# Table look-up by ScalarE masks and predicated copies, half of the softmax reciprocals spread by DMA, and packed feed-forward remainders in a two-layer transformer kernel

## The chip, the cores and the metric

The kernel runs on one core of a Trainium2 chip, in one launch. The metric is the device time of one execution in microseconds (us); three executions of the kernel before are given, with their median. The engines are called PE (TensorE), DVE (VectorE), ACT (ScalarE), POOL (GpSimd) and SP (SyncE, which here only issues transfers). Each engine runs its own instructions in order and waits on semaphores for the others.

## The reference

Two layers work on 1024 tokens of width 256. Only the first layer and one product of the second are touched by the change.

```python
xn = layernorm(x)
x = x + attention0(xn) + ffn0(xn)
#  attention0: 16 query heads and 4 key/value heads of 128, causal, over all 1024 tokens
#              softmax(q k^T / sqrt(128)) v, then the product with wo
#  ffn0:       gate, up = xn @ lut[gate_idx].T, xn @ lut[up_idx].T      # 688 wide
#              (silu(gate) * up) @ lut[down_idx].T                      # lut has 16 entries
xn = layernorm(x)
x = x + attention1(xn) + ffn1(xn)
#  ffn1:       (sigmoid(xn @ shared_gate.T) * (xn @ shared_up.T)) @ shared_down.T   # 176 wide
#              + the two best of 8 experts
```

The weights of `ffn0` arrive as integer indices from 0 to 15, and the kernel must turn them into numbers by the table `lut`.

## The kernel before, in words

Float32 products are made of three matmuls: every operand is split into a large part (`...h`, written by a copy on ACT) and a small part (`...l`, the difference, on DVE), and large x large, large x small and small x large are added up in PSUM.

**The first attention** runs in four groups (`g` 0 to 3), one key/value head with its four query heads each. Its order is written out by hand as a string of words: `EVEN` for groups 0 and 2, `ODD` for 1 and 3. Every engine walks through the same string and does its own part of each word, so the string fixes the order on all engines at once. With `u` for a block of 128 queries and `j` for a block of 128 keys:

- `Suh`: scores of query block u, heads from h (PE). `Muh`: their minimum of the negated scores (DVE, tile `nmin`). `Euh`: the exponentials (ACT, `prob`), with their sums in `ssum`.
- `Ru`: reciprocals of the sums (DVE, `rsum`).
- `Tuj`: four 128 x 128 transposes of a block of probabilities into one of two PSUM banks (PE), then the large part `pth` (ACT) and the small part `ptl` (DVE). Where j is above u, the word has another meaning: the reciprocals are transposed, so that they lie along the row on all partitions, and ACT copies them to `rbc`.
- `Vuj`: three matmuls of 512 columns that add values times probabilities (PE). With u = j, DVE also multiplies the sum by `rbc` into `on`, which POOL splits into `oh` and `ol`.
- `Ou`: output projection, twelve matmuls of 256 columns (PE), and its addition to `acc` (DVE).
- `N`, `P`: chunks of the value projection and of the next group's query and key projections. In the last group, P0, P2, P4 and P6 become `W0` to `W3`: the large part `w0h` (ACT) and small part `w0l` (DVE) of a piece of the looked-up weights.
- `L`: one step of the table look-up (DVE alone), 32 in each group. A step compares 576 columns of the indices with one value (`hit`, line 1115), then adds `hit` times the table's entry to the weights `w0` (the trace calls this tile `w`, line 1124). In the first step of a group DVE also converts the indices from integers to bf16 (`idxb`, line 1120).

**The first feed-forward stage** begins behind the last group. The 688 columns make five tiles of 128 and one of 48; gate and up have a tile of 128 weight columns each for all six, so the last of them is mostly padding. PE waits for the first four pieces of `w0l` before the first tile, and before the third tile for the product of the first one (`hid`). The shared expert of layer two is built alike, with tiles of 128 and 48 of its 176 columns.

**SP** issues the transfers in program order: for each next group `wq_st`, `wo_st` and `idx_st`, each as soon as its staging tile is free.

Of the kernel before, what the change touches and what calls it, by code (L numbers as in the profile page):

```python
# [12 lines left out]
I32 = mybir.dt.int32  # L13
U32 = mybir.dt.uint32
# [3 lines left out]
P = 128  # L18
# [14 lines left out]
ENTRIES = BLOCKS + TT  # L33
# [4 lines left out]
WCOLS = IT0 * P * KT  # L38
PIECE = 3 * WCOLS // G

# [47 lines left out]
M00 L S00  # L88
E00 L R0 S10
M10 N0 E10 E20 M20 M22 S20  # L90
T01 T00 N1 R1 S22
S30
T10 E22 V00 N2 R2 T12 V10 T11 T20 M30 N3 M32 S32
E30 T21 V11 E32 T23 O0 T22 M40 M41 S40
S41
T30 E40 V20 L V21 V22 R3 L T31 T32 E41 M42 M43 O1 E42 L L M50 E43 S42
S43
T34 T33 L V30 S50
V31 V32 R4 T40 M51 S51
V33 L T41 T42 O2 V40 E50 L E51 T43 S52  # L100
M52 S53
M53 V41 T45 T44 O3 V42 V43 E52 E53 L L T50 M60 S60
V44 L T51 T52 E60 S61
M61 R5 V50 T53 E61 V51 V52 S62
L L L M62 M63 T54 L L S63
E62 E63 T56 O4 V53 M70 T55 S70
V54 T60 E70 S71
M71 V55 T61 E71 L T62 S72
M72 T63 V60 V61 L O5 T64 R6 L T65 M73 V62 S73
V63 V64 V65 E72 L T67 L L T66 E73 P0 P1 T70 L V66 P2 R7 T71 T72 P3 P4 T73 V70 V71 T74 L  # L110
V72 V73 T75 T76 O6 L L L L P5 T78 T77 V74 V75 L P6 V76 V77 L P7 P8 P9 O7 L
"""
ODD = """
E00 S00
M00 M10 L R0 S10
S20
L E10 R1 M20 T01 T00 E20 S22
M22 T10 E22 V00 L R2 T12 S30
V10 M30 T11 E30 M32 S32
T20 T21 V11 E32 R3 S40  # L120
T23 M40 T22 M41 O0 T30 S41
V20 V21 T31 V22 E40 E41 L T32 O1 S42
S43
V30 V31 M42 E42 L M43 L T34 T33 S50
L V32 E43 M50 T40 T41 V33 S51
E50 E51 M51 L R4 T42 S52
M52 T43 L O2 V40 E52 M53 V41 S53
L T45 V42 T44 S60
V43 L E53 T50 M60 T51 S61
V44 M61 T52 R5 O3 V50 V51 E60 S62  # L130
E61 V52 L L M62 T53 M63 E62 S63
E63 L O4 T54 V53 L T56 L M70 S70
# [8 lines left out]
def attention_steps(text):  # L141
# [5 lines left out]
    steps, look_ups = [], itertools.count()  # L147
    for word in text.split():
        steps.append((word[0], next(look_ups)) if word == "L" else (word[0], *map(int, word[1:])))
# [1747 lines left out]
```

## Time and profile before

| | |
|---|---|
| median of 3 runs | 742.59 us (740.41 to 742.76) |
| the profiled execution | 742.41 us, of which its span is 740.7 us |
| mean granted clock of PE | 0.995 |
| PE busy | 690.4 us, 93% of the span |
| DVE busy | 583.5 us, 79% |
| ACT busy | 377.5 us, 51% |
| POOL busy | 209.2 us, 28% |
| the first attention's groups | 28 to 444 us of the span |

Busy time is time in which an engine has an instruction at work. Times in rows are counted from the start of the span. A profiled duration of a pipelined instruction is longer than the step from its start to the next one's start; where a sum is made of many such instructions, the step counts.

### The profile page before, as it was taken

The numbers are of one execution on the slowest core, as the hardware profiler recorded it, in microseconds if no ns is written. First come the engines' busy times: TensorE is split into PE (matmuls) and PEld (weight loads), VectorE is DVE, ScalarE is ACT, GpSimd is POOL, SyncE is SP. The second block draws the span as 40 slices with busy tenths as digits, with TensorE's granted clock in tenths as the row PEclk, the third lists the DMA queues.
The fourth block names the chain that finished last, engine by engine and source line by source line (L and its number), as shares of the span: only waits on it lengthen the run. The fifth ranks groups of instructions, "written<-read, shape, count | busy, mean of one in ns | idle before, by whom it ended". The sixth has DMA issues, their size and how long they took to land. (4 is left out here: it accounts for less than half of the span.)

```text
span 740.7 us, 11661 instructions
## 1 busy us (share of the span) xinstructions
PE 690.4 (93%) x4316; PEld 505.9 (68%) x4320; DVE 583.5 (79%) x1086; ACT 377.5 (51%) x795; POOL 209.2 (28%) x232
## 2 busy tenths in 40 slices
PE   7999999899999899999899979999987989899896
PEld 4888878788888788888788757888754443333225
DVE  7669998889998689998899996459677968778403
ACT  2565554455553555553755534346531455566673
POOL 6124111362312133212321113817135711111120
PEclk9999999999999999999999999999999999999999
DMA  5200010100010100000000004400979200000001
GB/s 199 79 1 1 1 37 2 60 2 0 3 35 1 61 1 1 1 1 1 1 1 1 0 1 120 109 0 35 204 172 227 48 3 1 3 3 1 2 1 58
DMA packets 14104, 27.36 MB, mean 37 GB/s; under 512 B 1832, under 2 KB 6952, under 8 KB 13920
## 3 DMA queue, kind: packets, MB, share of 16 engines
q1 hardware_dynamic: 13616, 24.25, 12.5%
q0 software_dynamic: 432, 2.36, 1.5%
q8 instruction: 35, 0.57, 0.3%
q14 instruction: 21, 0.17, 0.1%
HBM read 24.66 MB, written 4.21 MB: 39 GB/s over the span
## 5 line engine op out<-in xcount | busy, mean ns | idle before, releaser
L930 ACT ACTIVATE pth<-ps 128x512 fp32r<-128x512 f32 x144 | 82.8, 597 | 90.8 <-PE ps L1532 69.9
L916 ACT ACTIVATE prob<-ps,nmin 128x128 f32<-128x128 f32 (+7 forms) x128 | 94.0, 742 | 47.9 <-DVE nmin L1165 47.4
L739 POOL CAST oh<-on 128x512 fp32r<-128x512 f32 x32 | 27.3, 854 | 312.5 <-DVE on L1185 312.5
L1124 DVE SCALAR_TENSOR_TENSOR w<-hit,lut_sb,w 128x576 f32<-128x576 bf16 x128 | 110.1, 860 | 1.5
L1302 DVE TENSOR_REDUCE low<-ps 128x1 f32<-128x512 f32 (+3 forms) x192 | 95.8, 550 | 19.0 <-PE ps L1415 18.8
L1176 DVE TENSOR_TENSOR ptl<-ps,pth 128x512 fp32r<-128x512 f32 x144 | 95.7, 682 | 15.2 <-ACT pth L930 15.0
L1039 ACT ACTIVATE pt<-ps 128x512 f32<-128x512 f32 (+3 forms) x192 | 81.4, 497 | 43.1 <-PE ps L1415 42.2
L1165 DVE TENSOR_REDUCE nmin<-ps 128x1 f32<-128x640 f32 (+6 forms) x88 | 88.8, 1018 | 11.7 <-PE ps L1415 11.4
L1532 PE MATMUL ps<-ident,prob 128*128 128x128 f32 x576 | 81.7, 274 | 2.6 <-DVE ptl L1176 2.3
L1532 PEld LDWEIGHTS ps<-ident,prob 128*128 128x128 f32 x576 | 66.2, 140 | 14.4 <-DVE ptl L1176 6.9
L1415 PE MATMUL ps<-qs,ks 99*128 99x512 bf16 (+3 forms) x192 | 58.7, 336 | 10.5 <-DMA qs<-rows 6.2
L1415 PE MATMUL ps<-pth,vh 128*128 128x512 f32 x144 | 64.2, 446 | 3.9 <-DVE ptl L1176 2.4
L1415 PE MATMUL ps<-kh,qh 128*128 128x512 f32 (+4 forms) x192 | 62.6, 380 | 2.0 <-ACT prob L916 1.9
L1415 PE MATMUL ps<-ks,qs 96*128 96x512 bf16 (+3 forms) x192 | 57.5, 328 | 5.3 <-DVE low L1302 4.9
L1415 PE MATMUL ps<-ptl,vh 128*128 128x512 f32 x144 | 57.0, 396 | 0.0
L1415 PE MATMUL ps<-pth,vl 128*128 128x512 f32 x144 | 56.8, 394 | 0.0
L1415 PEld LDWEIGHTS ps<-qs,ks 99*128 99x128 bf16 x192 | 17.4, 97 | 57.3 <-ACT pt L1039 35.0
L1415 PE MATMUL ps<-kh,ql 128*128 128x512 f32 (+4 forms) x192 | 55.4, 343 | 0.0
L1415 PE MATMUL ps<-kl,qh 128*128 128x512 f32 (+4 forms) x192 | 55.3, 342 | 0.0
L1415 PE MATMUL ps<-maskb,identb 128*128 128x128 bf16 (+2 forms) x236 | 53.5, 229 | 0.0
L836 POOL TENSOR_SCALAR_AFFINE_SELECT pt<-pt 128x512 f32<-128x512 f32 x32 | 20.3, 634 | 115.0 <-ACT pt L1039 114.9
L1115 DVE TENSOR_SCALAR hit<-idxb 128x576 bf16<-128x576 bf16 x128 | 45.9, 359 | 0.1
(219 smaller groups left out, 1567.7 us busy)
## 6 DMA issues: line engine op xcount, KB each, us to landing
qs<-scratch SPq DMA_DIRECT2D x24, 128.0 KB, 8.8
ks<-scratch SPq DMA_DIRECT2D x24, 128.0 KB, 10.0
wq_st<-wqk SPq DMA_DIRECT2D x4, 640.0 KB, 4.3
idx_st<-idx SPq DMA_DIRECT2D x4, 576.0 KB, 4.9
wo_st<-wo SPq DMA_DIRECT2D x4, 512.0 KB, 3.3
share<-shares SPq DMA_DIRECT2D x4, 512.0 KB, 6.8
acc<-x SPq DMA_DIRECT2D x2, 512.0 KB, 4.4
w_st<-w SPq DMA_DIRECT2D x1, 1024.0 KB, 6.2
```

What stands on the lines that cost most here:

```text
L739: pool.tensor_copy(oh[:, u % 2, :], on[:]).then_inc(osplit, 1)
L836: pool.affine_select(out=slots, in_=slots, compare_op=ALU.is_ge, fill=0.0, base=0, pattern=[[0, HG], [1, P]], channel_multiplier=-1).then_ ...
L916: ins = act.activation(probabilities(i, h), unit_scores(i, h0)[:, k, :, :], ACT.Exp, scale=-1.0, bias=nmin[:, i % 2, h:h + 1], accum_out=s ...
L930: act.activation(pth[:, b % PT_RING, :], src, ACT.Copy).then_inc(tr_h, 1)
L1039: act.activation(pt1[:, n % PT1_RING, 0:q1 - q0], ps[:, n % AHEAD, 0:q1 - q0], ACT.Exp, scale=-1.0).then_inc(b_e, 1)
L1115: dve.tensor_scalar(hit[:, n % 2, :], idxb[:, cols], float(n // 2), None, ALU.is_equal).then_inc(s_piece, 1)
L1124: dve.scalar_tensor_tensor(out=piece, in0=hit[:, half, :], scalar=lut_sb[:, j:j + 1], in1=piece, op0=ALU.mult, op1=ALU.add).then_inc(s_pie ...
L1165: dve.tensor_reduce(nmin[:, i % 2, h:h + n], unit_scores(i, h), AX_XY, ALU.min).then_inc(nm, 1)
L1176: dve.tensor_tensor(ptl[:, b % PT_RING, :], ps[:, T_BANK + ENTRY_NO[key] % 2, :], f32(pth[:, b % PT_RING, :]), ALU.subtract).then_inc(tr_l, 1)
L1302: dve.tensor_reduce(dst, ps[:, bank:bank + -(-width // BANK), :].rearrange("p b n -> p (b n)")[:, 0:width], AX_X, ALU.min).then_inc(a_min, 1)
L1415: return pe.matmul(out_, l, r, start=first, stop=last, skip_group_check=True, **kw)
L1532: ins = pe.transpose(o, src, ident[:])
```

## The change

The parts of the change, in the order of the diff:

- Both order strings are new. They have two new words: `I`, which begins a group's look-up, and `B`, which makes a mask.
- The look-up is built differently. At `I`, ACT converts the indices and fills the group's part of `w0` with the table's entry 0. At `B`, ACT makes a mask by Relu of (index + 1 - j), which is above zero for indices from j on; three masks are in turn. At `L`, DVE copies entry j over the weights where the mask isn't zero. There are 30 masks and 30 copies in a group, each 544 columns wide.
- The reciprocals of query blocks 4 to 7 (`BY_DMA = 4`) are no longer transposed by PE and copied by ACT. SP writes `rsum` (16 bytes a partition) to memory, waits, and reads it back to all partitions into `rbc`, which now has two buffers. 16 of 32 blocks go that way.
- The last 48 columns of gate and of up share one tile of weights, gate in rows 0 to 47 and up in rows 64 to 111 of the product, in both feed-forward stages. The zeroing of `w0` by POOL is gone.

```diff
-ENTRIES = BLOCKS + TT
+BY_DMA = 4
+ENTRIES = BLOCKS + BY_DMA
...
-WCOLS = IT0 * P * KT
-PIECE = 3 * WCOLS // G
+GATE_UP = KT * (2 * IT0 - 1) * P
+W0_COLS = GATE_UP + IT0 * D
+PIECE = W0_COLS // G
+UP_AT = P // 2
+MASKS = 3
+LOOK_UPS = 2 * (LUT - 1)
...
 EVEN = """
-M00 L S00
-E00 L R0 S10
-M10 N0 E10 E20 M20 M22 S20
+I S00 M00 M10 E00 R0 S10 N0 E10 S20
+M20 T01 T00 R1 N1 E20 M22 T10 S22
...
+            def spread_sums(g):
+
+                for u in range(BY_DMA, TT):
+                    k, odd = spread_no(g, u), u % 2
+                    if k > 1:
+                        sp.wait_ge(r_in[odd], 16 * (k - 1))
+                    sp.wait_ge(rc, g * TT + u + 1)
+                    sp.dma_start(sums[odd], rsum[:, u % 2, :]).then_inc(r_out[odd], 16)
+                    sp.wait_ge(r_out[odd], 16 * k)
+                    sp.wait_ge(onorm, g * TT + u - 1)
+                    sp.dma_start(rbc[:, odd, :], sums[odd:odd + 1].rearrange("a q h -> a (q h)").broadcast_to([P, P * HG])
+                                 ).then_inc(r_in[odd], 16)
+
...
+            def first_entry(g):
+
+                act.wait_ge(s_idx, (g + 1) * 16)
+                if g > 0:
+                    act.wait_ge(s_mask, g * LOOK_UPS)
+                act.activation(idxb[:], idx_st[:], ACT.Copy).then_inc(s_idxb, 1)
+                act.wait_ge(s_idxb, g + 1)
+                act.wait_ge(s_lut, 16)
+                act.wait_ge(s_below, 2)
+                act.activation(w0[:, g * PIECE:(g + 1) * PIECE], idxb[:], ACT.Identity, scale=0.0,
+                               bias=lut_sb[:, 0:1]).then_inc(s_first, 1)
+
+            def index_mask(g, n):
+
+                if g * LOOK_UPS + n >= MASKS:
+                    act.wait_ge(s_piece, g * LOOK_UPS + n + 1 - MASKS)
+                j, cols = 1 + n // 2, slice(n % 2 * (PIECE // 2), (n % 2 + 1) * (PIECE // 2))
+                act.activation(from_on[:, n % MASKS, :], idxb[:, cols], ACT.Relu,
+                               bias=below[:, j:j + 1]).then_inc(s_mask, 1)
...
-                dve.wait_ge(s_piece, g * (4 * LUT) + 2 * n + 1)
-                dve.scalar_tensor_tensor(out=piece, in0=hit[:, half, :], scalar=lut_sb[:, j:j + 1], in1=piece,
-                                         op0=ALU.mult, op1=ALU.add).then_inc(s_piece, 1)
-                if n + 1 < 2 * LUT:
-                    compare(n + 1)
+                dve.wait_ge(s_mask, g * LOOK_UPS + n + 1)
+                if j == 1:
+                    dve.wait_ge(s_first, g + 1)
+                else:
+                    dve.wait_ge(s_piece, g * LOOK_UPS + n - 1)
+                dve.copy_predicated(piece, from_on[:, n % MASKS, :].bitcast(I16),
+                                    lut_sb[:, j:j + 1].broadcast_to([P, PIECE // 2])).then_inc(s_piece, 1)
...
-                        dve.wait_ge(tr_r, n + 1)
+                        if u < BY_DMA:
+                            dve.wait_ge(tr_r, g * BY_DMA + u + 1)
+                        else:
+                            dve.wait_ge(r_in[u % 2], 16 * spread_no(g, u))
...
-                    for which in range(2):
+                    for which in range(2 if it < IT0 - 1 else 1):
                         o = ps[:, 2 * (n % 2) + which, :]
...
-                    for which in range(2):
+                    for which in range(2 - it):
```

The diff shows how the strings begin; what they make of an engine's program is read from the order of its instructions, at three places.

**The start of an EVEN group on DVE** (it serves groups 0 and 2). `nmin` is the minimum, `vl` the small part of the values. Before, from the first minimum on:

```order
L1165 TENSOR_REDUCE nmin<-ps 128x4
L1120 CAST idxb<-idx_st 128x1152
L1115 TENSOR_SCALAR hit<-idxb 128x576
L1124 SCALAR_TENSOR_TENSOR w_65<-hit,lut_sb,w_65 128x576
L1115 TENSOR_SCALAR hit<-idxb 128x576
L1124 SCALAR_TENSOR_TENSOR w_65<-hit,lut_sb,w_65 128x576
L1115 TENSOR_SCALAR hit<-idxb 128x576
L1171 RECIPROCAL rsum<-ssum 128x4
L1165 TENSOR_REDUCE nmin<-ps 128x4
L1139 TENSOR_TENSOR vl<-ps,vh 128x512
```

The same place on DVE in the changed kernel:

```order
L1216 TENSOR_REDUCE nmin<-ps 128x4 x2
L1222 RECIPROCAL rsum<-ssum 128x4
L1190 TENSOR_TENSOR vl<-ps,vh 128x512
L1216 TENSOR_REDUCE nmin<-ps 128x2
L1227 TENSOR_TENSOR ptl<-ps,pth 128x512
```

And ACT there in the changed kernel, behind the last projection's copy `qh`:

```order
L923 ACTIVATE qh<-ps 128x512 x4
L935 ACTIVATE idxb<-idx_st 128x1088
L939 ACTIVATE w_67<-idxb,lut_sb 128x1088
L974 ACT_TABLE_LOAD
L974 ACTIVATE prob,ssum<-ps,nmin 128x128 x4
```

The conversion has moved from DVE to ACT, ahead of the first exponentials, and nothing of the look-up stands between the first minimum and the reciprocals any more.

**The end of the last group on DVE**, from the last three probability blocks' small parts to the first product of the feed-forward stage (`hid`). Before:

```order
L1176 TENSOR_TENSOR ptl<-ps,pth 128x512 x2
L1124 SCALAR_TENSOR_TENSOR w_65<-hit,lut_sb,w_65 128x576
L1115 TENSOR_SCALAR hit<-idxb 128x576
L1176 TENSOR_TENSOR ptl<-ps,pth 128x512
L1151 TENSOR_TENSOR w0l<-w_65,w0h 128x768
L1185 TENSOR_TENSOR on<-ps,rbc 128x512
L1124 SCALAR_TENSOR_TENSOR w_65<-hit,lut_sb,w_65 128x576
L1115 TENSOR_SCALAR hit<-idxb 128x576
L1124 SCALAR_TENSOR_TENSOR w_65<-hit,lut_sb,w_65 128x576
L1151 TENSOR_TENSOR w0l<-w_65,w0h 128x768 x2
L1224 TENSOR_TENSOR hid_101<-ps,act_100 128x512 x2
```

In the changed kernel:

```order
L1227 TENSOR_TENSOR ptl<-ps,pth 128x512 x2
L1202 TENSOR_TENSOR w0l<-w_67,w0h 128x704
L1177 COPY_PREDICATED w_67<-from_on,lut_sb 128x544
L1227 TENSOR_TENSOR ptl<-ps,pth 128x512 x2
L1251 TENSOR_TENSOR acc<-ps,acc 128x256
L1243 TENSOR_TENSOR on<-ps,rbc 128x512
L1177 COPY_PREDICATED w_67<-from_on,lut_sb 128x544 x3
L1202 TENSOR_TENSOR w0l<-w_67,w0h 128x704
L1177 COPY_PREDICATED w_67<-from_on,lut_sb 128x544 x2
L1202 TENSOR_TENSOR w0l<-w_67,w0h 128x768 x2
L1285 TENSOR_TENSOR hid_103<-ps,act_102 128x512 x2
```

The fourth piece of `w0l`, for which PE waits before the feed-forward stage, stood ahead of the last `on`; now it stands behind it and behind three copies.

**SP's queue** while the groups run. Before, the transfers for group 1 and the first for group 2:

```order
L626 DMA wq_st<-wqk 128x1280
L629 DMA wv_st<-wv 128x512
L631 DMA wo_st<-wo 128x1024
L633 DMA idx_st<-idx 128x1152
L626 DMA wq_st<-wqk 128x1280
```

In the changed kernel:

```order
L656 DMA wq_st<-wqk 128x1280
L659 DMA wv_st<-wv 128x512
L661 DMA wo_st<-wo 128x1024
L663 DMA idx_st<-idx 128x1088
L647 DMA sums<-rsum 128x4
L650 DMA rbc<-sums 128x512
L647 DMA sums<-rsum 128x4
L650 DMA rbc<-sums 128x512
```

Four such pairs now stand in each group, ahead of the weights of the group after the next.

## Rows read from the trace of the kernel before

**Rows 1.** Windows: stretch, length, busy time by engine, granted clock, DMA share, GB/s.
```profile
28.00:140.00 112.00, 110.23 (x689) 92.40 (x687) 98.07 (x165) 58.87 (x131) 27.59 (x28) 1.00 0.04 12
140.00:148.00 8.00, 6.20 (x40) 4.97 (x41) 7.70 (x14) 6.30 (x23) 0.53 (x1) 1.00 0.41 139
148.00:244.00 96.00, 96.00 (x592) 81.18 (x591) 88.84 (x147) 49.34 (x100) 29.02 (x30) 1.00 0.03 10
244.00:252.00 8.00, 5.84 (x32) 5.02 (x32) 4.21 (x9) 4.51 (x15) 0.00 (x0) 0.79 0.32 116
252.00:348.00 96.00, 95.10 (x575) 78.82 (x574) 86.98 (x147) 48.86 (x98) 24.32 (x26) 1.00 0.00 1
348.00:356.00 8.00, 6.03 (x47) 5.30 (x45) 6.39 (x11) 3.96 (x17) 3.80 (x2) 1.00 0.01 3
356.00:420.00 64.00, 63.87 (x408) 53.98 (x409) 59.67 (x99) 37.30 (x78) 12.44 (x12) 1.00 0.00 1
420.00:444.00 24.00, 16.90 (x98) 12.69 (x96) 23.37 (x41) 10.76 (x18) 1.88 (x2) 1.00 0.00 1
```
**Rows 2.** DVE's groups of instructions in the stretch 420 to 444.
```profile
L1124 DVE SCALAR_TENSOR_TENSOR w<-hit,lut_sb,w 128x576 f32<-128x576 bf16 x11 | 9.6, 870 | 0.1
L1151 DVE TENSOR_TENSOR w0l<-w,w0h 128x768 fp32r<-128x768 f32 x4 | 3.8, 953 | 0.0
```
**Rows 3.** Timeline of PE near 125: start, duration, instruction.
```profile
125.23 0.60 PE L1532 MATMUL ps<-ident,rsum 128*128 128x128 f32 x4
125.66 0.60 PE L1532 MATMUL ps<-ident,prob 128*128 128x128 f32 x4
...
130.68 0.40 PE L1415 MATMUL ps<-xh,wq_h 128*128 128x512 f32 x1
...
132.08 0.39 PE L1415 MATMUL ps<-xh,wq_h 128*128 128x512 f32 x1
```
**Rows 4.** Timeline of PE where groups 1 and 2 begin.
```profile
143.29 0.40 PE L1532 MATMUL ps<-ident,rsum 128*128 128x128 f32 x2 [1.22 <-DVE rsum L1171]
245.65 0.62 PE L1532 MATMUL ps<-ident,rsum 128*128 128x128 f32 x4 [1.51 <-DVE rsum L1171]
247.36 0.36 PE L1415 MATMUL ps<-wv_h,xh 128*128 128x256 f32 x1 [0.65 <-DVE vl L1139]
```
**Rows 5.** Timeline of DVE where group 2 begins.
```profile
240.57 2.35 DVE L1120 CAST idxb<-idx_st 128x1152 bf16<-128x1152 int32 x1
```
**Rows 6.** Windows: one microsecond behind that wait.
```profile
249.00:250.00 1.00, 1.00 (x6) 1.00 (x6) 0.00 (x0) 1.00 (x5) 0.00 (x0) 0.50 0.00 0
```
**Rows 7.** Timeline of DVE near 127: two look-up steps.
```profile
126.52 0.82 DVE L1124 SCALAR_TENSOR_TENSOR w<-hit,lut_sb,w 128x576 f32<-128x576 bf16 x1
127.25 0.30 DVE L1115 TENSOR_SCALAR hit<-idxb 128x576 bf16<-128x576 bf16 x1
127.59 0.82 DVE L1124 SCALAR_TENSOR_TENSOR w<-hit,lut_sb,w 128x576 f32<-128x576 bf16 x1
```
**Rows 8.** Timeline of ACT: one exponential and what follows it.
```profile
48.17 0.69 ACT L916 ACTIVATE prob<-ps,nmin 128x512 f32<-128x512 f32 x1 [0.61 <-DVE nmin L1165]
48.75 0.19 ACT L916 ACTIVATION_READ_ACCUMULATOR prob<-ps,nmin 128x1 f32 x1
```
**Rows 9.** Timeline of PE where the feed-forward stage begins, its first and third tile.
```profile
444.04 0.50 PE L1415 MATMUL ps<-xh,w0h 128*128 128x512 f32 x1
452.28 0.50 PE L1415 MATMUL ps<-xh,w0h 128*128 128x512 f32 x1 [0.93 <-DVE hid L1224]
```
**Rows 10.** Timeline of SP's queue behind the shared expert's first product.
```profile
545.35 0.33 SPq L665 DMA_DIRECT2D shares<-combt  x1
548.82 1.63 SPq L671 DMA_DIRECT2D share<-shares  x2
```
**Rows 11.** DMA issues: count, KB each, median us to landing.
```profile
out<-acc SPq DMA_DIRECT2D x4, 256.0 KB, 2.2
rt_st<-router SPq DMA_DIRECT2D x1, 8.0 KB, 1.6
```

More of the change, by code:

```diff
@@ L112 @@
 """
 ODD = """
[L114 to L132, printed above, removed]
@@ L138 @@
 """
 def attention_steps(text):
-    steps, look_ups = [], itertools.count()
+    steps, count = [], {"L": itertools.count(), "B": itertools.count()}
     for word in text.split():
-        steps.append((word[0], next(look_ups)) if word == "L" else (word[0], *map(int, word[1:])))
-    assert next(look_ups) == 2 * LUT
+        steps.append((word, next(count[word])) if word in count else (word[0], *map(int, word[1:])))
+    assert next(count["L"]) == next(count["B"]) == LOOK_UPS
     return steps
@@ L224, in two_layers @@
         iota_i = keep.tile("iota_i", [P, TT, E], I32)
+        below_i = keep.tile("below_i", [P, LUT], I32)
+        below = keep.tile("below", [P, LUT], F32)
         lut_sb = keep.tile("lut_sb", [P, LUT], F32)
@@ L231, in two_layers @@
         looked = Region(keep.at)
-        w0 = looked.tile("w0", [P, 3 * WCOLS], F32)
+        w0 = looked.tile("w0", [P, W0_COLS], F32)
         parted = Region(keep.at)
@@ L260, in two_layers @@
         ptl = ra.tile("ptl", [P, PT_RING, BANK], F32R)
-        rbc = ra.tile("rbc", [P, BANK], F32)
+        rbc = ra.tile("rbc", [P, 2, BANK], F32)
         on = ra.tile("on", [P, BANK], F32)
@@ L276, in two_layers @@
         assert rm.at - rest_at >= 4 * T * SIZE[F32]
-        w0h = rm.tile("w0h", [P, 3 * WCOLS], F32R)
-        w0l = rm.tile("w0l", [P, 3 * WCOLS], F32R)
+        w0h = rm.tile("w0h", [P, W0_COLS], F32R)
+        w0l = rm.tile("w0l", [P, W0_COLS], F32R)
         rl = Region(rm.at)
@@ L350, in two_layers @@
         sc, nm, ex, rc = sem("sc"), sem("nm"), sem("ex"), sem("rc")
+        r_out, r_in = [[sem(f"r_{way}{odd}") for odd in range(2)] for way in ("out", "in")]
         tr, tr_h, tr_l, tr_r = sem("tr"), sem("tr_h"), sem("tr_l"), sem("tr_r")
@@ L379, in two_layers, with spread_no @@
         block = ctx.enter_context(nc.Block())
+        sums = nc.dram_tensor("sums", (2, P, HG), F32, kind="Internal").ap()
+        SPREAD = [(g, u) for g in range(G) for u in range(BY_DMA, TT)]
+        def spread_no(g, u):
+            odd = u % 2
+            return sum(1 for a, b in SPREAD if b % 2 == odd and (a, b) <= (g, u))
         shares = nc.dram_tensor("shares", (E, T), BF16, kind="Internal").ap()
@@ L1520, in turn_block @@
                     else:
-                        pe.wait_ge(tr_r, before * TT + old[0] + 1)
+                        pe.wait_ge(tr_r, before * BY_DMA + old[0] + 1)
                 if is_block(key):
@@ L1856, in pad, with packed @@
         return np.pad(w, ((0, 0), (0, n - w.shape[1])))
-    inner = IT0 * P
-    gate_up = [tiles(pad(a["L0_ffn_" + n].T, inner)).reshape(P, WCOLS) for n in ("gate_idx", "up_idx")]
-    down = tiles(pad(a["L0_ffn_down_idx"], inner).T).reshape(P, WCOLS)
+    def packed(gate, up, inner):
+        full = inner // P * P
+        last = np.concatenate([pad(gate[:, full:], UP_AT), pad(up[:, full:], P - UP_AT)], axis=1)
+        return np.concatenate([gate[:, :full], last], axis=1), up[:, :full]
+    gate_up = [tiles(w).reshape(P, -1)
+               for w in packed(a["L0_ffn_gate_idx"].T, a["L0_ffn_up_idx"].T, INTER0)]
+    down = tiles(pad(a["L0_ffn_down_idx"], IT0 * P).T).reshape(P, IT0 * D)
     idx0 = np.concatenate([*gate_up, down], axis=1).reshape(P, G, PIECE).transpose(1, 0, 2)
```

137 lines of the change are left out of this document (81 added, 56 removed).

## The prediction

> **What bounds the kernel now.** I read the page's busy times first, which the table above has: PE is busy 93% of the span, DVE 79%, ACT 51%. So PE sets the time, and the question is what the change takes off PE and what PE waits for. The windows over the first attention show where it waits [rows 1]. The reader is to see eight stretches, 416 us, with 400.2 us of PE busy: in 148 to 244 it never rests, and the idle 15.8 us lie in a few places. At the starts of groups 1, 2 and 3 it is 1.8, 2.2 and 2.0 us; in the last 24 us it is 7.1 us, while DVE is busy for 23.37 of the 24. DVE adds up to 375 us in the eight stretches, ACT to 220. The end of the last group is the only place where DVE is the bound.
>
> **What the change takes off PE.** Everything here is in steps from one instruction's start to the next one's.
> - Sixteen blocks of reciprocals are no longer transposed. Four such transposes take 0.43 us [rows 3], so 16 x 0.43 = 6.9 us. PE is the bound around them, so I count it whole.
> - Six matmuls of 512 columns take 1.40 us [rows 3], 0.233 us each. The first feed-forward stage loses six in each half, 12 x 0.233 = 2.8 us; PE has no wait behind the third tile there that would swallow it.
> - The shared expert loses 12 as well, again 2.8 us. Behind it the expert shares go out by SP at 545.35 and must land before they are read back at 548.82 [rows 10]. These 3.5 us are 1.9 more than the 1.6 us of a transfer of 8 KB [rows 11]: it queues behind the stack transfers, which don't come earlier by PE's gain. So between 0.9 (all of the 1.9 grows by it) and 2.8 us remains; I take 1.8.
>
> Sum: 11.5 us.
>
> **What the look-up costs, engine by engine.** Two steps of the old look-up start 1.07 us apart [rows 7], so 128 of them stand for 137 us of DVE. The new ones are 120 predicated copies of 544 columns. No row shows such an instruction. From below I bound it by the comparison, 0.30 us for 576 columns; the nearest row is the old multiply-add with 576 columns of the same tiles, 0.73 to the next start [rows 7]; from above by twice that row, some 1.3 us. For 544 columns I take 0.68, since it writes the same float32 tile. That is 82 us, and DVE falls from 375 to about 315, with the four index conversions gone too.
>
> ACT takes up 120 masks. An exponential of 512 columns with its bias from a tile goes on to the next after 0.58 us [rows 8]; for 544 I take 0.61, 73 us together (bounds 0.5 and 0.75). At each `I` it makes two passes over 1088 columns, at most 2.5 us by that row; I take 2.1, since what an instruction costs beside its columns counts once, four times 8.4 us. It loses 16 copies of `rbc`, about 8 us. ACT comes to 293 of some 400 us. No engine but PE is full then.
>
> A rule weighs against this: the Trainium skill, ScalarE: Activation LUTs, in its rules for kernel authors, says to put `relu` on VectorE and not on ScalarE, since VectorE is up to three times faster in bf16. By that page's cost of an ACTIVATE with a bias operand (280 ns and 0.833 ns a column, 93 ns of overlap) a mask would be 0.64 us, an estimate, and the 73 us would be 77. The sum is the same by both, for ACT's time isn't in it; the rule's other consequence is the last rival below.
>
> **What this gives back of PE's waits.**
> - Start of group 2: DVE converts the indices for 2.35 us [rows 5] before it comes to the reciprocals, and PE waits 1.51 us for those and then 0.65 us for `vl` [rows 4]. Behind that the granted clock is 0.50 for about 3.3 us, of which one microsecond is shown [rows 6]; at half speed 1.65 us of work are lost. In the new order nothing of the look-up stands between the minimum and the reciprocals on DVE. The conversion goes to ACT, which sits idle there until the first minimum comes. I take all of it: 1.51 + 0.65 + 1.65 = 3.8 us.
> - Starts of groups 1 and 3: a look-up stands before the reciprocals there too, and PE waits 1.22 us at group 1 [rows 4]. The scores' own chain stays. I take 1.0 each, 2.0 us.
> - Start of group 0: ACT now makes its two passes (2.1 us) before its exponentials. That delays PE by some 0.8 us, and its wait for the values, of 0.7 us, goes. Nothing.
> - Last 24 us: 11 look-up steps (11.8 us) and four `w0l` of 0.95 us stand on DVE [rows 2]. Counting in the new order gives eight copies (5.4 us) and three `w0l` before the last `on`: 7 us less on DVE, where PE idles 7.1 us. Behind this stands a chain, transposes, `pth`, `ptl`, values, with only two PSUM banks, so not all comes back. I take 4.0 (bounds 1 and 7).
>
> Sum: 9.8 us.
>
> **What it adds.** PE starts the feed-forward stage at 444.04 and its third tile at 452.28, 8.24 us later [rows 9]. It hardly waited for the fourth `w0l`. Now that piece comes after `on` (0.69), three copies (2.0) and itself (0.8): 3.5 us of waiting, then 24 matmuls (5.6) and the last output projection (1.4), 10.5 us. That is 2.3 us more. What was late next, ACT's table load and the first `hid`, is then on time. And masks on ACT will sometimes stand in front of a `pth`: bounds are 0 and 2.8 us, the idle time that all of DVE's look-ups left on PE outside the places above (15.8 less 1.8, 2.2, 2.0 and 7.1, all in rows 1). I take 1.5.
>
> The DMA round trip I cost at nothing. A transfer of 8 KB lands after 1.6 us and one of 256 KB after 2.2 [rows 11]; with two issues and a longer way back it is 5 to 7 us. Between the reciprocals and their use in the new order, PE has some 10 us of work in groups 0 and 2 for block 4, and more for the rest; the least is block 7 in the last group, with four transposed blocks, five value blocks and an output projection, about 6.6 us, plus waits. It is the cover that is thinnest. In its own sentence: the Trainium skill, DMA: Bandwidth & Descriptors, Anatomy of one DMA, gives about 2.0 us fixed for each transfer, so 4 us for the trip before any bytes; the trace agrees in size with its 1.6 and 2.2.
>
> **The sum.** The profiled execution took 742.41 us, the median is 742.59, so one stands for the other. 742.4 - 11.5 - 9.8 + 2.3 + 1.5 = 724.9; I say **725**, and 720 to 730 for this case.
>
> **Rivals.**
> - *PE's waits vanish almost wholly.* The other bounds of the tail (3 more), of the masks (1.5) and of the shared expert (1) give 719.5. For it speaks 148 to 244, where PE doesn't idle though DVE was busy for 88.84 of the 96 us. Against: the chain through two banks.
> - *ACT becomes what DVE was.* Masks hold up `pth` in the tail, where nine masks and three weight copies join ten `pth`, and at the groups' starts: the 9.8 us fall to 2 or 3. 732 to 734.
> - *The DMA trip is too long.* If it is 11 us rather than 7, DVE stands at `on` and PE a little later, in four places by 2 to 4 us: 731 to 737.
> - *The copy runs at half the rate*, 1.3 us: 156 us of DVE, more than before. The starts of groups still win, the tail doesn't: 731.
> - *Slower: masks in front of the exponentials and `pth` all over.* PE has only one transposed block in advance, so a mask of 0.61 us in the wrong place is PE's wait. All 120 are 73 us. The change is slower by over 0.3% from 744.7 on, which is 21 us of exposed masks, with the 1.5 counted: 0.29 of them. At one half it is 760. This is what the rule on `relu` above would bring, a slower engine for the same work. For it: ACT's part of each block is serial with PE. Against: ACT idles for almost half of these stretches and still has a quarter free.
>
> **How the numbers follow.** Chances: the forecast 0.54, waits vanish 0.12, ACT late 0.15, DMA 0.07, half rate 0.03, slower 0.06, and 0.03 that these add up to no change. 0.3% (2.2 us) is about what a measurement of this kernel can tell from no change. So faster 0.91, the same 0.03, slower 0.06. The range takes in the first rival and reaches into the DMA's: 718 to 737, with about 0.1 outside on the slow side and little on the other.
>
> **What the changed profile would show.** PE's reciprocals transposed 64 times, not 128. A `COPY_PREDICATED` mean near 0.75 us long with a step near 0.68, and Relu near 0.7. DVE near 78% of the attention's time, ACT near 73%. No clock of 0.50 where group 2 begins. Idle PE of about 3 us in the last group's end, and about 3.5 between the last values and the first feed-forward tile. Wrong it would be if DVE waits for `rbc`'s transfer, if PE's waits for `pth` or `prob` grow beyond a few us, if that 3.5 us wait drags the clock down, or if the steps of the copies come out above 0.9.

## The result, and the profile after

The changed kernel took **724.97 us** (median of 4, 723.06 to 727.82) beside 742.67 us before (median of 4, 740.41 to 746.14). The ratio is 0.9764, 95% interval 0.973 to 0.9797. The profiled execution took 724.73 us, its span 723.0. The forecast of 725 was met, but partly by luck: misses of opposite sign cancelled. Some executions of a kernel take over 1.5% longer than its fastest; medians below are over all executions, and ratios leave those out.

The page's busy times after the change:

```profile
PE 677.5 (94%) x4228; PEld 497.6 (69%) x4232; DVE 544.1 (75%) x946; ACT 454.9 (63%) x907; POOL 205.9 (28%) x233
```

The same windows as [rows 1], moved with the groups, then the wait before the feed-forward stage, two stretches of layer two, and the four groups together (length, PE, PEld, DVE, ACT and POOL busy, granted clock, DMA):

```profile
28.00:132.00 104.00, 103.05 (x643) 87.86 (x642) 84.80 (x126) 77.44 (x153) 23.60 (x26) 1.00 0.08 23
132.00:140.00 8.00, 7.08 (x54) 6.09 (x53) 5.11 (x9) 6.98 (x22) 3.79 (x2) 1.00 0.30 105
140.00:230.00 90.00, 90.00 (x543) 75.53 (x542) 80.18 (x114) 66.41 (x126) 26.41 (x28) 1.00 0.08 23
230.00:238.00 8.00, 8.00 (x68) 7.56 (x67) 5.93 (x10) 6.25 (x20) 3.88 (x2) 1.00 0.27 83
...
333.00:341.00 8.00, 7.08 (x53) 5.96 (x51) 5.11 (x9) 6.98 (x22) 3.79 (x2) 1.00 0.00 0
...
398.00:422.00 24.00, 20.05 (x111) 16.34 (x109) 19.67 (x30) 17.52 (x29) 2.68 (x2) 0.93 0.04 12
422.00:432.00 10.00, 4.80 (x15) 3.87 (x16) 8.30 (x9) 4.67 (x6) 2.67 (x2) 0.83 0.01 2
...
611.00:615.00 4.00, 4.00 (x18) 1.05 (x16) 2.44 (x4) 0.78 (x3) 0.00 (x0) 0.57 0.00 0
...
675.00:690.00 15.00, 12.13 (x52) 3.16 (x52) 1.36 (x4) 7.42 (x17) 1.27 (x2) 0.66 0.01 3
28.00:421.60 393.60, 387.07 (x2407) 328.34 (x2405) 332.55 (x484) 295.35 (x586) 99.89 (x100) 1.00 0.08 22
```

PE idles 6.5 us in the 393.6 us of the four groups, where it idled 15.8 of 416. The waits of [rows 4] at the group starts are gone; 0.9 us is left at groups 1 and 3, where ACT's first `prob` is late, and nothing at group 2. The clock of 0.50 of [rows 6] is gone too. In exchange there are new places with a low clock: 0.93 in the last group's end, 0.83 behind it, and 0.57 in 611 to 615 and 0.66 in 675 to 690, where the code is the same as before. Each is a mixture of full clock (2.4 GHz) and half clock (1.2 GHz), here a granted clock of 0.5.

PE where the feed-forward stage begins (start, duration, instruction, wait); it answers to [rows 9]:

```profile
421.39 0.40 PE L1476 MATMUL ps<-pth,vl 128*128 128x512 f32 x1
427.20 0.80 PE L1476 MATMUL ps<-xh,w0h 128*128 128x512 f32 x1 [5.41 <-DVE w0l L1202]
427.79 0.63 PE L1476 MATMUL ps<-xl,w0h 128*128 128x512 f32 x1
...
430.33 0.39 PE L1476 MATMUL ps<-xl,w0h 128*128 128x512 f32 x1
...
435.72 0.40 PE L1476 MATMUL ps<-xh,w0h 128*128 128x512 f32 x1
```

DVE before and during that wait, with POOL's two instructions in the same microseconds:

```profile
420.15 0.42 DVE L1251 TENSOR_TENSOR acc<-ps,acc 128x256 f32<-128x256 f32 x1
421.88 1.05 DVE L1243 TENSOR_TENSOR on<-ps,rbc 128x512 f32<-128x512 f32 x1 [1.31 <-issue]
422.85 3.52 DVE L1177 COPY_PREDICATED w<-from_on,lut_sb 128x544 f32<-128x544 int16 x3
426.27 0.87 DVE L1202 TENSOR_TENSOR w0l<-w,w0h 128x704 fp32r<-128x704 f32 x1
```
```profile
423.00 1.04 POOL L773 CAST oh<-on 128x512 fp32r<-128x512 f32 x1 [13.51 <-DVE on L1243]
424.12 1.63 POOL L775 TENSOR_TENSOR ol<-on,oh 128x512 fp32r<-128x512 f32 x1
```

The first matmuls come 0.43 to 0.59 us apart and not 0.233, for some 3 us: half clock. The three copies stand 1.14 us apart while POOL works. The groups of the new operations:

```profile
L1177 DVE COPY_PREDICATED w<-from_on,lut_sb 128x544 f32<-128x544 int16 x120 | 101.2, 881 | 0.1
L947 ACT ACTIVATE from_on<-idxb,below 128x544 bf16<-128x544 bf16 x120 | 84.9, 744 | 3.8 <-DVE w L1177 3.7
L1243 DVE TENSOR_TENSOR on<-ps,rbc 128x512 f32<-128x512 f32 x16 | 17.2, 1074 | 3.9 <-PE ps L1476 2.4 <-issue 1.3
L1240 DVE TENSOR_TENSOR on<-ps,rbc 128x512 f32<-128x512 f32 x16 | 10.9, 679 | 0.0
```

Where the gain stood at five places of the two profiled executions:

| place | before | after | moved | forecast |
|---|---|---|---|---|
| last value matmuls | 443.6 | 421.4 | -22.2 | -15.2 |
| third feed-forward tile | 452.28 | 435.72 | -16.6 | -12.9 |
| expert shares go out | 545.35 | 524.56 | -20.8 | -18.5 |
| expert shares read back | 548.82 | 526.58 | -22.2 | -17.5 |
| end of the span | 740.7 | 723.0 | -17.7 | -17.5 |

### The profile page after: what moved, and what is told of

Its sections match the earlier page's. It is cut to its first block, busy times and chain, and to the rows that moved or that the text cites. A ratio compares the mean times of both kernels' runs of the same rounds, so it can differ in the third digit from the quotient of the medians.

```text
span 723.0 us, 11614 instructions
## 1 busy us (share of the span) xinstructions
PE 677.5 (94%) x4228; PEld 497.6 (69%) x4232; DVE 544.1 (75%) x946; ACT 454.9 (63%) x907; POOL 205.9 (28%) x233
## 3 DMA queue, kind: packets, MB, share of 16 engines
q1 hardware_dynamic: 18224, 28.35, 15.8%
## 4 chain that ended last, share of the span: by engine, by line
PE 78%; DVE 10%; ACT 4%; issue 3%; DMA 2%; POOL 2%; SPq 1%; POOLq 0%; DVEq 0%; ACTq 0%
PE ps L1476 67%; PE ps L1593 9%; DVE low L1363 3%; POOL xhid L858 2%; DMA qs<-rows 1%; ACT pt L1099 1%; ACT prob L974 1%; DVE w L1177 1%; DVE xn L1146 1%; DVE stats L1128 1%; DVE xhid L1421 1%; DVE acc L1269 1%; SPq L716 1%; DMA share<-shares 1%; DMA acc<-x 1%
## 5 line engine op out<-in xcount | busy, mean ns | idle before, releaser
L988 ACT ACTIVATE pth<-ps 128x512 fp32r<-128x512 f32 x144 | 84.4, 598 | 59.3 <-PE ps L1593 43.2
L1363 DVE TENSOR_REDUCE low<-ps 128x1 f32<-128x512 f32 (+3 forms) x192 | 96.0, 550 | 20.5 <-PE ps L1476 20.3
L1227 DVE TENSOR_TENSOR ptl<-ps,pth 128x512 fp32r<-128x512 f32 x144 | 96.6, 682 | 16.2 <-ACT pth L988 15.8
L773 POOL CAST oh<-on 128x512 fp32r<-128x512 f32 x32 | 24.2, 757 | 287.6 <-DVE on L1243 180.6
L1216 DVE TENSOR_REDUCE nmin<-ps 128x1 f32<-128x640 f32 (+6 forms) x88 | 89.9, 1021 | 17.7 <-PE ps L1476 16.9
L1177 DVE COPY_PREDICATED w<-from_on,lut_sb 128x544 f32<-128x544 int16 x120 | 101.2, 881 | 0.1
L947 ACT ACTIVATE from_on<-idxb,below 128x544 bf16<-128x544 bf16 x120 | 84.9, 744 | 3.8 <-DVE w L1177 3.7
L1593 PE MATMUL ps<-ident,prob 128*128 128x128 f32 x576 | 83.6, 274 | 3.7 <-DVE ptl L1227 3.7
L1476 PE MATMUL ps<-qs,ks 99*128 99x512 bf16 (+3 forms) x192 | 59.3, 338 | 10.5 <-DMA qs<-rows 6.2
L1476 PEld LDWEIGHTS ps<-qs,ks 99*128 99x128 bf16 x192 | 17.5, 98 | 59.7 <-ACT pt L1099 33.8
L870 POOL TENSOR_SCALAR_AFFINE_SELECT pt<-pt 128x512 f32<-128x512 f32 x32 | 20.3, 634 | 119.3 <-ACT pt L1099 119.2
## 6 DMA issues: line engine op xcount, KB each, us to landing
ks<-scratch SPq DMA_DIRECT2D x24, 128.0 KB, 10.5
```

Of the source, the lines that this page charges most:

```text
L773: pool.tensor_copy(oh[:, u % 2, :], on[:]).then_inc(osplit, 1)
L870: pool.affine_select(out=slots, in_=slots, compare_op=ALU.is_ge, fill=0.0, base=0, pattern=[[0, HG], [1, P]], channel_multiplier=-1).then_ ...
L947: act.activation(from_on[:, n % MASKS, :], idxb[:, cols], ACT.Relu, bias=below[:, j:j + 1]).then_inc(s_mask, 1)
L988: act.activation(pth[:, b % PT_RING, :], src, ACT.Copy).then_inc(tr_h, 1)
L1177: dve.copy_predicated(piece, from_on[:, n % MASKS, :].bitcast(I16), lut_sb[:, j:j + 1].broadcast_to([P, PIECE // 2])).then_inc(s_piece, 1)
L1216: dve.tensor_reduce(nmin[:, i % 2, h:h + n], unit_scores(i, h), AX_XY, ALU.min).then_inc(nm, 1)
```

## The experiments

Three chips were used. Each ratio is to the kernel before on the same chip (medians 742.8 to 743.1 us). "Clock" is the mean granted clock over all runs, "last values" the start of the last value matmul in the profile.

| kernel | median, us | ratio (95%) | clock | last values |
|---|---|---|---|---|
| before | 743.1 | | 0.990 | 443.6 |
| changed, run again | 724.36 | 0.9769 (0.9725 to 0.9813) | 0.984 | 421.3 |
| fourth `w0l` early | 727.57 | 0.9777 (0.9734 to 0.982) | 0.984 | 421.8 |
| PE kept busy in that wait | 722.67 | 0.9724 (0.9685 to 0.9763) | 0.990 | 421.4 |
| masks on DVE | 734.66 | 0.9868 (0.9833 to 0.9903) | 0.983 | 430 |
| old order | 748.85 | 1.0063 (1.0034 to 1.0093) | 0.983 | 451.8 |
| old order, later masks | 730.14 | 0.9864 (0.9822 to 0.9907) | 0.987 | 431.5 |
| remainders not packed | 727.32 | 0.9801 (0.9765 to 0.9837) | 0.988 | 421.4 |
| all sums by PE | 743.6 | 1.0005 (0.998 to 1.0031) | 0.986 | 442.0 |
| all sums by PE, later | 744.08 | 1.002 (0.9995 to 1.0044) | 0.989 | 443.1 |
| filled waits in layer two | 724.87 | 0.9765 (0.9746 to 0.9785) | 0.990 | 421.4 |
| old operations, new order | 788.36 | 1.0603 (1.0573 to 1.0632) | 0.971 | 479.8 |
| end mended | 720.58 | 0.968 (0.9639 to 0.972) | 0.990 | 422.4 |

**The late fourth piece.**

```diff
+    steps.remove(("W", 3))
+    steps.insert(steps.index(("W", 2)) + 1, ("W", 3))
```

> One edit: the fourth piece of the weights' small part is made directly behind the third, ahead of the last product of the sums, so the first feed-forward tile needn't wait for it. Theory A (the late piece costs its wait, and the low clock behind it): the 5.4 us wait falls to about 1, the granted clock stays 1.00 there, and the third tile, then limited by ACT's table load and the first hid, starts 10 to 11 us behind the last values and not 14.1; the time falls by 3 to 5 us, to 720 to 722. Rival B (another thing of the end is late anyway: the remaining copies and weights in front of the first hid on DVE): the wait only moves to the third tile, and the time falls by less than 1.5 us. Rival C (0.88 us more on DVE inside the last group delays the small parts there): no gain at all.

In the last group's order, `W3` now stands directly behind `W2`. The trace is as theory A has it: the first tile follows the last values without a wait, the clock is 1.00, and the third tile starts at 432.50, 3.2 us earlier, limited by `hid`:

```profile
422.04 0.39 PE L1479 MATMUL ps<-xh,w0h 128*128 128x512 f32 x1
...
432.50 0.50 PE L1479 MATMUL ps<-xh,w0h 128*128 128x512 f32 x1 [3.27 <-DVE hid L1288]
```

The time doesn't show it: of six runs two took 722 us, the traced one among them, and four 727 to 729, and the ratio isn't lower than the changed kernel's. What gave it back isn't settled by this run; its lead was 1.6 us when the expert shares went out, and its mean clock was as low.

**The half clock by itself.** `keep_clock(22)`, 22 matmuls whose results nobody reads, ahead of PE's wait for the fourth `w0l`.

> One edit: 22 matmuls of 512 columns whose result is not used are put on PE ahead of its wait for the fourth piece of the weights' small part, so that PE is busy through the 5.4 us. Theory A (the low clock behind the wait costs about 1.5 us by itself): the first tile starts at the same time, the clock is 1.00 behind it, and the third tile comes 1 to 1.5 us earlier: 723 to 724. Rival B (the first tiles are limited by ACT's Silu chain, not by PE's speed): no difference that can be measured. Rival C (a low clock there also triggers what follows): more than 2 us.

The third tile starts at 434.39, 1.3 us earlier, with the first tile where it was (427.24). From the second one on, the matmuls behind the wait are 0.233 apart again:

```profile
421.63 4.92 PE L1476 MATMUL ps<-identb 128*128 128x512 bf16 x22
427.24 0.50 PE L1476 MATMUL ps<-xh,w0h 128*128 128x512 f32 x1 [0.69 <-DVE w0l L1202]
427.58 0.39 PE L1476 MATMUL ps<-xl,w0h 128*128 128x512 f32 x1
427.81 0.40 PE L1476 MATMUL ps<-xh,w0l 128*128 128x512 f32 x1
```

So the low clock there costs 1.3 us. The median is 1.7 to 2.3 us lower than the changed kernel's, but the intervals of the ratios overlap, so the time doesn't choose between the theories.

**Masks on DVE.** A comparison ahead of each copy takes the place of Relu:

```diff
-                    elif st[0] == "B":
-                        index_mask(g, st[1])
...
+                dve.tensor_scalar(from_on[:, n % MASKS, :], idxb[:, cols], float(j), None,
+                                  ALU.is_ge).then_inc(s_mask, 1)
```

> One edit: the 120 masks are made by DVE (a comparison in bf16 at its fast rate, one ahead of each copy), not by ACT's Relu. The Trainium skill, ScalarE: Activation LUTs, rules for kernel authors, says that relu belongs on VectorE. Theory A (DVE has room everywhere but in the last group's end, and ACT's masks hardly stood on the path): masks take about 120 x 0.27 = 32 us more of DVE, ACT loses 85 us; the last group's end gets 2 to 4 us longer, the rest gains nothing: 725 to 731. Rival B (ACT's masks did hold up the probabilities' large parts): the groups get shorter by 1 to 2 us each, and the time falls to 718 to 722.

DVE in the last group's end of that kernel:

```profile
425.66 0.30 DVE L1172 TENSOR_SCALAR from_on<-idxb 128x544 bf16<-128x544 bf16 x1
425.87 0.78 DVE L1188 COPY_PREDICATED w<-from_on,lut_sb 128x544 f32<-128x544 int16 x1
...
432.74 1.35 DVE L1172 TENSOR_SCALAR from_on<-idxb 128x544 bf16<-128x544 bf16 x1
```

A mask costs DVE 0.21 us to the next start, ACT 0.64. The operation is three times faster there, as the Trainium skill, ScalarE: Activation LUTs, rules for kernel authors, says of `relu`; yet the kernel is 1% slower. Theory A is right for the last group alone. The last values come 8.7 us later (in an execution of 739.63 us, above this kernel's median). Of these, 3.0 are the last group, where PE waits 4.7 and 1.2 us for `ptl` behind masks, copies and `w0l`, and 2.8 and 1.0 in the changed kernel. The other 5.7 arose in the groups before it, where theory A took DVE to have room; one wait there is of 2.1 us for `acc`. Rival B's gain isn't there: no group got shorter, and PE waits 3.2 us for `prob`, not less than the 2.7 with ACT's masks.

**The order alone.** The old strings, converted: a mask `B` stands where a look-up stood, with its copy `L` two look-ups later. In the second such run each mask stands one place later, one ahead of its copy.

> The new operations in the old order of steps (the index conversion at the first look-up, each mask where a look-up stood and its copy two look-ups later, no transposes of the reciprocals of blocks 4 to 7). It isolates the newly searched order. Theory A (the order was half of the gain: the starts of groups and the way the blocks interleave): the group starts keep waits of 1 to 2 us for the reciprocals and the minima, and the time is 732 to 738. Rival B (the cheaper operations gave nearly all, and the order followed): within 2 us of 725. Rival C (the old order leaves too little cover for the transfer of the reciprocals, so DVE stands before the sums' product): 740 or more.

> As the run with the old order of steps, but each mask stands one look-up place later, one ahead of its copy, so that ACT doesn't come to a mask before its buffer is free: in the first such run ACT stood 30 us for that, in 24 places. Theory A (it was where I had put the masks that made the old order slow): it falls from 748.9 to 735 or less. Rival B (the old order itself, with its waits for the exponentials at the groups' starts, doesn't suit the new operations): it stays at 744 or more.

The groups of masks on ACT up to the last values, first with early and then with late masks (last columns: idle before them and why):

```profile
L960 ACT ACTIVATE from_on<-idxb,below 128x544 bf16<-128x544 bf16 x120 | 87.7, 746 | 30.1 <-DVE w L1190 30.0
```
```profile
L960 ACT ACTIVATE from_on<-idxb,below 128x544 bf16<-128x544 bf16 x120 | 85.8, 744 | 3.9 <-DVE w L1190 3.9
```

And what PE waited for in the same stretch, with early and then with late masks (total, times, longest):

```profile
PE ps L1489 <- ACT prob L987: 16.3, 9, 2.9
PE ps L1606 <- ACT prob L987: 3.7, 4, 1.1
```
```profile
PE ps L1489 <- ACT prob L987: 7.2, 5, 2.2
PE ps L1606 <- ACT prob L987: 2.8, 4, 1.1
```

The first run was slower than theory A had it, and not by rival C's cause, for DVE waits at most 0.8 us at a product of the sums; in the second, theory A held. With masks too early ACT stands at the semaphore, since all three mask buffers are full, and what queues behind it are the exponentials: the last values come 20.3 us later than with the same instructions one place further on, and the kernel is 0.6% slower than before. Of the 20.3 us, 12 are PE's idle time (25.4 beside 13.3 us); the granted clock is 0.98 in these groups and 1.00 in the other run, which makes the rest. That was my placement, not the old order. With late masks the old order is 5 us slower than the new one in the median. The new operations in the old order move the last values by 12 us (443.6 to 431.5), the new order by another 10; it gives about half of that back behind them, since the old order has its `w0l` in time (the first tile follows at once).

**Old operations, new order.**

> The kernel before with the new order of steps: its own look-up (comparison and multiply-add on DVE, 32 steps, the two extra ones at the group's start and end), all reciprocals transposed by PE, the transposes of blocks 4 to 7 directly behind those of the diagonal block. Theory A (the new order is good only with the new operations, as masks in the wrong place showed; DVE has 1.07 us in each place now and not 0.71): no faster than before, 741 to 750. Rival B (the order is good by itself, worth the 10 us by which the last values come earlier between the old and the new order with the new operations): 732 to 737.

Much slower than either theory: 788 us. PE waits, from 28 to 440 us, for `prob` in four places and for `ptl` in fifteen:

```profile
PE ps L1402 <- ACT prob L903: 16.5, 4, 6.2
PE ps L1519 <- DVE ptl L1163: 15.9, 15, 2.3
```

ACT's `prob` in turn waits 63 us for `nmin`, behind look-up steps of 1.07 us on DVE, and the clock falls to 0.971. The new order isn't better in itself; with the old operations it is worse than the old one. This run undid the look-up and the DMA together; no run undid the look-up alone.

**The reciprocals.** `BY_DMA = 8`, with the transposes of blocks 4 to 7 ahead of those of the diagonal block in the first run (`T45 T44`) and behind them in the second.

> The changed kernel with all 32 blocks of reciprocals transposed by PE and copied by ACT, none by the transfer; everything else stays. Theory A (PE is the bound around the 16 transposes): 16 x 0.43 = 6.9 us more, 731 to 733. Rival B (the transposes fill gaps of PE, above all in the last group's end, where it idles): 3 to 5 us more, 728 to 730. Rival C (the copies of rbc on ACT, about 8 us, hold up probabilities too): more than 8 us, 733 to 736. The product of the sums reads rbc in order again, so that it should take 0.68 us as in blocks 0 to 3 and not 1.07.

> As the run with all reciprocals by PE, but their transposes stand behind those of the diagonal block and not ahead of them. In the first such run the last values came 20.6 us later, of which 6.9 are the transposes and some 9 us waits for the small probability parts. Theory A (the place cost the rest, since only two banks take turns and the diagonal block's large and small parts started one entry later): 731 to 735. Rival B (any further entry in the turn of two banks stalls it, wherever it stands): 740 or more.

Both runs cost 19 us, nearly the whole gain. Every theory of the first was too low; in the second, rival B's 740 or more came out. PE in the first of them:

```profile
103.53 0.60 PE L1593 MATMUL ps<-ident,prob 128*128 128x128 f32 x4
103.97 0.60 PE L1593 MATMUL ps<-ident,rsum 128*128 128x128 f32 x4
105.71 0.66 PE L1593 MATMUL ps<-ident,prob 128*128 128x128 f32 x4 [1.14 <-DVE ptl L1227]
...
191.97 0.60 PE L1593 MATMUL ps<-ident,rsum 128*128 128x128 f32 x4
192.64 0.55 PE L1593 MATMUL ps<-ident,prob 128*128 128x128 f32 x3
```

The waits for `ptl`, to the last values, with the sums by PE and then in the changed kernel:

```profile
PE ps L1593 <- DVE ptl L1227: 12.6, 14, 2.4
```
```profile
PE ps L1593 <- DVE ptl L1227: 3.7, 2, 2.8
```

The transposes share two banks with the probabilities. A block of reciprocals takes a bank for one turn, and the block behind it, as at 105.71, waits for a bank whose `ptl` isn't done. Of the 20.6 us by which the last values come later, 16 x 0.43 = 6.9 are transposes and 8.9 are waits; about 1.6 is clock (0.97 in the last 112 us, 3.4 lost, against 1.7 to 1.8 in the changed kernel). The 3 us left aren't in the waits; steps such as 191.97 to 192.64, 0.67 us where 0.43 is usual and no wait is given, point to where they are. Ahead of the diagonal block or behind it made no difference. That the turn of the banks is the cause is argued from these waits and not separated from a rival: the 16 copies of `rbc` on ACT came back too, and DVE waited 34.7 us for `pth` where it had waited 15.8. Nor does the kernel before, whose order was made for 32 transposes, show such a cost: PE waits 6.8 us for `ptl` there. `on` took 680 ns for all 32 blocks there, as expected.

**The packing.** The matmuls saved are done again, their results unused.

> The changed kernel with the saved matmuls of the two remainders done again, their results unused: six more in each half of the first feed-forward stage, twelve in all, and twelve in the shared expert. Theory A (PE bounds both stages): each set costs 12 x 0.233 = 2.8 us of PE; the first stage gets 2.8 us longer, the shared expert between 1.0 and 2.8 (it lost 1.4 between the two traces), so 728.5 to 730.5 in all. Rival B (ACT's activation and DVE's products of the short tile are the bound there, PE has slack): under 1.5 us together. Rival C (the expert shares' transfer swallows the shared expert's part): 2.8 us, 727.8.

The last first-product matmul starts at 475.2 and not 471.3; 1.1 us of that is there at the first `hid` already (half clock lasted longer), so the stage costs 2.8, as worked out. The shares go out at 529.9 instead of 524.6, 1.4 us more. The median rises by 2.4 to 3.0, a little below the range of theory A, with overlapping intervals.

**The low clock in layer two.** Seven added matmuls ahead of each group's wait for its rows.

> The changed kernel with seven matmuls of 512 columns, results unused, put on PE in the second attention where it waits for a group's transferred rows, three places. Theory A (the stretches of half clock in the second attention follow from PE's idle 1.1 to 1.9 us there, and cost 4 to 7 us where they happen): the stretches behind these places go, and the time falls to 718 to 721 with a smaller spread. Rival B (the stretches come from the thin work of that stage as a whole, and only move): no difference, 724 to 726, with half clock in the windows elsewhere. Rival C (the added matmuls run past the transfer's end): up to 2 us slower.

Inconclusive. The mean clock rose to 0.990, worth 3.6 us over 724, but three fills of 1.68 us are 5.0 us, and the time is the same. The trace is of the slowest of the six executions, 732.59 us. In it PE still idles 1.69 us where it did, 8.5 us behind a fill, so they didn't stand at the waits. Half clock didn't appear in 600 to 660, but it did in the first feed-forward stage and the experts.

**A better version.** The fourth `w0l` early; two copies moved behind the first two `ptl` of block 7; the last five copies and the last two pieces of weights moved behind the first products of the feed-forward stage, whose down product is their first reader.

```diff
+LATE = [("L", n) for n in range(25, 30)] + [("B", n) for n in range(28, 30)]
...
+    return [st for st in steps if st not in LATE]
...
                     if n == 1:
                         add_unit(G - 1, TT - 1)
+                        for k in range(25, 30):
+                            look_up(G - 1, k)
+                    if n in (2, 3):
+                        small_weights(n + 2)
```

> The changed kernel with its last group's end mended: the fourth piece of the weights' small part directly behind the third; two copies that stand between the last sums' product and the first two probability parts of block 7 put behind them; and the last five copies and the last two pieces of weights, which only the down product reads, put behind the first products of the feed-forward stage. Theory A (this work only stood in the way): the wait of 2.8 us before block 7's transposes falls to about 1, the first feed-forward tile starts right behind the last values, and the third 7 to 9 us behind them instead of 14.1: 5 to 7 us by that, 718 to 720. Rival B (as in the run with the early fourth piece, the gain goes to low clock and to the transfers behind it): 722 to 726. Rival C (the late pieces hold up the fifth tile or the down product): 724 or more, with waits there.

> The changed kernel once more, unchanged, on the chip of the other three runs, to compare with: 724 to 727, mean clock 0.985.

720.58 us against 724.36 for the changed kernel on the same chip; the intervals of the ratios just miss each other (0.9639 to 0.972, 0.9725 to 0.9813). That is between theories A and B. Inside the last group nothing was gained: the wait in front of block 7's transposes fell from 2.76 to 1.14 us, another of 2.18 us for `ptl` came behind it, and the last values come 1.0 us later. The third tile starts at 429.65, 6.1 us earlier, without a wait. At the shares it leads by 5.2 us. Then SP's queue, of the changed kernel and of this one:

```profile
524.56 0.32 SPq L697 DMA_DIRECT2D shares<-combt  x1
526.58 0.94 SPq L703 DMA_DIRECT2D share<-shares  x2
```
```profile
519.34 0.32 SPq L710 DMA_DIRECT2D shares<-combt  x1
525.15 0.94 SPq L716 DMA_DIRECT2D share<-shares  x2
```

In the trace with PE kept busy in its wait:

```profile
523.34 0.32 SPq L697 DMA_DIRECT2D shares<-combt  x1
527.83 0.94 SPq L703 DMA_DIRECT2D share<-shares  x2
```

and POOL in the mended version:

```profile
528.87 8.92 POOL L871 TENSOR_TENSOR xhid<-xhid,share 128x512 bf16<-128x512 bf16 x8 [10.83 <-DMA share<-shares]
```

From its issue to the reading back, the write of the shares takes 5.8 us instead of 2.0, and 3.8 us of the lead are lost; POOL stands, PE waits for it six times, and the clock is 0.68 in 542 to 552. The transfers of the stacks are still under way then: the DMA share stays near 1.1 for three microseconds behind the issue, where it falls to 0 after one in the changed kernel. PE's lead isn't what makes the write long, though. The shares go out 7.8 us behind the last issue of a stack transfer in both traces. The write takes 4.5 us in the trace with PE kept busy, with a lead of 1.2 us, and 6.0 us in that with filled waits, which has no lead; with the early fourth piece and a lead of 1.6 us it takes 1.5. So this is a cost of some executions, and what makes the transfers last longer in them is open.

## Why the prediction was right, and where it was wrong

**PE bounds the kernel; no cover is lacking.** Right, but for the end, below. DVE has 84% of the groups' time busy (332.55 of 393.6) and ACT 75%; forecast were 78 and 73. Copies step by 0.66 to 0.71 us where POOL rests (0.68 forecast), masks by 0.64 (0.61). That the copies' mean is 881 ns and not 750 comes from the 37 of 120 that overlap an instruction of POOL: they last up to 1.87 us, the other 83 at most 0.80.

**Transposes, 6.9 us.** Right as PE's own time, wrong as what the edit is worth. The step "PE is the bound around them, so I count it whole" left out what else hangs on them, the turns in the two banks and the copies on ACT: taking them back in this order costs 20.6 us up to the last values. I think that much of the 7 us more that the groups gained (22.2, not 15.2) is of this kind, since PE's busy time there fell by 13.1 us and not by 8.6; that isn't shown. How much is open, for the effects don't add up: undoing the DMA alone costs 19 us, the order alone 5, with a total of 18.

**Waits at the group starts.** Right in place: group 2 lost its wait and its half clock, and 0.9 us stays at groups 1 and 3.

**Last 24 us, 4.0 us.** PE's idle time fell from 7.1 to 3.9, 3.2 us; but a wait of 2.76 us for `ptl` is now followed by half clock, 1.7 us lost (0.93 over 24 us). I had not counted on that.

**Masks before `pth`, 1.5 us.** Nearly nothing here: outside the places above PE idles 1 us. This rests on where the masks stand: the slower rival lay near, for in the old order one place made the kernel slower than before.

**The end, the step that failed.** "3.5 us of waiting, then 24 matmuls (5.6) and the last output projection (1.4), 10.5 us. That is 2.3 us more." It was 14.1 us from the last values to the third tile. Counted alike before and after, from the start of the last value matmul, that is 14.3 beside 8.7, so 5.7 more. The wait was 5.4 us: `on` with its strided `rbc` took 1.05 and not 0.69, and the three copies 3.4 and not 2.0, since POOL split `on` beside them. Half clock added 1.3 to 1.5. I had named the clock as what would prove me wrong, and put no price on it.

**The DMA trip, nothing.** Right: `sums` landed after 1.4 us and `rbc` 4.2 us after its issue, 5.6 us in all for the last block. The one wait of DVE that could be the trip's, 1.31 us before `on` at 421.88, ends when PE's last value matmul does (421.39 and 0.40 long).

**Packing, 2.8 and 1.8.** The first stage gave 2.8. The shared expert gave 1.4 at the place where the shares go out, not 2.8; why only half is open. The queueing behind the stacks' transfers, which was to grow by 1.0 us, didn't: the write took 2.0 us in this trace and 3.5 before. As the other traces have 1.5 to 6.3 us for it, that is luck and not a term.

**Layer two, nothing.** Wrong in the trace. From the reading back of the shares on, code and work are the same, and yet of 22.2 us 17.7 were left. At 678.19 PE has waited 1.90 us and then runs at half clock to about 690. Before, the same wait was followed by half clock for some 4 us only:

```profile
698.00:702.00 4.00, 3.61 (x13) 0.70 (x13) 0.00 (x0) 1.57 (x3) 0.00 (x0) 0.57 0.00 0
```

Half clock in 611 to 615 is new, behind a wait of 1.69 us that the kernel before has too. How much of this belongs to the change isn't known. Behind the same 1.90 us, half clock lasts 7 us in the second trace of the changed kernel and 4 in that of the mended end. The mean clock over the runs is 0.990 before and 0.984 or 0.985 after, and 0.0055 x 723 is 4.0 us; but at least 1.7 of these are the half clock ahead of the feed-forward tiles, which is in the term of the end already, and the only trace of the kernel before had 0.995, better than its runs' mean. So my estimate from these numbers for layer two is some 2 us in the mean, and why is open.

So the total came out right as a sum of five differences from the forecast, in the two traces: 7.0 us more in the groups, 3.4 less at the end, 1.4 less up to the shares, 2.4 more by their short write, and 4.5 less in layer two. Of the rivals none came true; that of waits that vanish did so for the groups, and the end took it back.

## What to carry to other kernels

Where work shares two banks that take turns, its own instructions can be a small part of what it costs: 6.9 us of transposes cost 20.6 when they were put back. A producer in another engine's queue, which runs in order, can stand too early as well as too late: a mask one place too early cost 19 us in the median. An order fits the operations that it was found with; change either one and search again. And when a stage ends in a wait, look at what comes behind it that nobody needs yet.

## What the runs showed of the hardware

- The granted clock goes with much of the spread between runs of one kernel: the mended version took 724.02 us at 0.981, 720.33 at 0.990 and 713.38 at 0.997. Half clock followed waits of PE of 1.51 us (before, group 2), 1.90, 2.76 and 5.41 us, and lasted some 3 to 11 us. It didn't follow every one: 3.27 us with the early fourth piece and 2.10 us in the last group before were followed by 1.00.
- POOL at work slows DVE. A predicated copy of 544 columns steps by 0.66 us alone and 1.14 beside POOL's two instructions on `on`. In the whole changed kernel, the 83 copies that meet no instruction of POOL last 0.75 to 0.80 us, the 37 that overlap one 0.76 to 1.87. A bf16 comparison took 1.35 us instead of 0.3 in the same place.
- A float32 operand in SBUF read 16 bytes apart makes a product of 512 columns 1.07 us long instead of 0.68 (16 products each); with it read in order again, all 32 took 0.68.
